# One sampled shift per image instead of one per pair, head products of the mixing matrix stacked in pairs, and stage times moved by one to three tiles

## The edit

The shift of an image is taken once, from 32 keys of each of its two neighbours (64 in a tile of their own, `k_sample`, loaded by six DMAs per image), in three units of six tiles instead of five units of up to four tiles of 128 keys per pair. The shift row is made once and stored to both q tiles. The eight products of the mixing matrix become four with two heads stacked on the partitions, and the product before them is split in two column groups. VectorE also keeps the largest reciprocal of the denominators, which goes into the flag. Stage times move by one to three tiles.

```diff
 CHUNK = 384
-SAMPLE = P
+SAMPLE = 64
 DEN_LIMIT = 1e30
+DEN_LOWEST = 1e-6
...
-def attend(nc, a, t_all, sample, worst=None):
+def attend(nc, a, t_all, sample, worst=None, worst_inverse=None):
...
         shift = [sb(f"shift{j}", [P, KT], F16) for j in range(2)]
-        rows = [sb(f"rows{j}", [KT, P], F16) for j in range(2)]
+        rows = [sb(f"rows{j}", [KT, P], F16) for j in range(1 if sample else 2)]
+        k_sample = sb("k_sample", [3 * CI, sample or 1], F16)
         s_ps = [ps(f"s_ps{b}", [P, 2, 512]) for b in range(2)]
...
         LCH = COLS // 4
+        HALF_HEADS = HEADS // 2 * C
         ident = sb("ident", [P, P])
         w_v2 = sb("w_v2", [P, HEADS * C])
-        qk_t = sb("qk_t", [C, HEADS, 2 * C])
+        qk_t = sb("qk_t", [P, HEADS // 2, 2 * C])
         gate, gate_b = sb("gate", [P, 2 * EXPERTS]), sb("gate_b", [P, 1])
...
         gram = sb("gram", [P, C])
-        gram_v = sb("gram_v", [C, HEADS * C])
+        gram_v = sb("gram_v", [P, HEADS // 2 * C])
         mix_m = sb("mix_m", [P, P])
...
         z_ready, t_written, t_saved, worst_done = sem("z_ready"), sem("t_written"), sem("t_saved"), sem("worst_done")
-        shift_set, rows_cast = sem("shift_set"), sem("rows_cast")
+        worst_i_done = sem("worst_i_done")
+        shift_set, rows_cast, sample_in = sem("shift_set"), sem("rows_cast"), sem("sample_in")
         row_in = [sem(f"row_in{j}") for j in range(2)]
...
         LOAD = 7 * 16
+        SAMPLE_LOAD = 6 * 16
         SBS = 2 * NSB
...
         KEYS = sample or CHUNK
-        score_units = [("score", tuple((t, 0) for t in range(u, min(u + 4, KT)))) for u in range(0, KT, 4)] if sample else \
+        TILES = KT // 3
+        score_units = [("score", tuple((t, 0) for t in range(u, u + TILES))) for u in range(0, KT, TILES)] if sample else \
                       [("score", ((t, c),)) for t in range(KT) for c in range(chunks)]
...
         UNITS = len(shift_units)
+        SHIFT_AT = (74, 80, 86, 92)
         plan = []
-        for j in range(2):
-            for u, (kind, what) in enumerate(shift_units):
-                plan.append((j * PAIR_TILES + 9 + 32 * u // UNITS, kind, (1 - j, u, what), "v"))
-        IN_AT, SUM_AT, CENTRE_AT, SQUARE_AT = (15, 63), (20, 68), (22, 70), (27, 76)
-        VAR_AT, RSTD_AT, NORM_AT, BACK_AT = (34, 83), (39, 88), (42, 93), (46, 98)
+        if sample:
+            plan += [(SHIFT_AT[u], kind, (0, u, what), "v") for u, (kind, what) in enumerate(shift_units)]
+        else:
+            for j in range(2):
+                for u, (kind, what) in enumerate(shift_units):
+                    plan.append((j * PAIR_TILES + 9 + 32 * u // UNITS, kind, (1 - j, u, what), "v"))
+        IN_AT, SUM_AT, CENTRE_AT, SQUARE_AT = (15, 65), (22, 72), (24, 74), (28, 78)
+        VAR_AT, RSTD_AT, NORM_AT, BACK_AT = (34, 84), (38, 89), (42, 94), (49, 98)
         for r in range(2):
             plan += [(BACK_AT[r] + 2 * i, "back", (r, i), "a") for i in range(NT // 3)]
-        plan += [(46, "gram", (), "v"), (49, "gram_v", (), "a"), (52, "mix", (), "v")]
-        plan += [(57 + 2 * c, "mixed", (c,), "v") for c in range(NCH)]
+        plan += [(48, "gram", (), "v"), (51, "gram_v", (), "a"), (55, "mix", (), "v")]
+        plan += [(58 + 2 * c, "mixed", (c,), "v") for c in range(NCH)]
         plan += [(104 + 2 * c, "logits", (c,), "v") for c in range(COLS // 2 // LCH)]
...
+            def load_sample(first, second):
+                for g, ki in enumerate((first, second)):
+                    keys = slice(g * (sample // 2), (g + 1) * (sample // 2))
+                    for r, part in enumerate(("qk_hi", "qk_lo", "qk_hi")):
+                        sp.dma_start(k_sample[r * CI:(r + 1) * CI, keys],
+                                     a[part][ki, 0, CI:2 * CI, 0:sample // 2]).then_inc(sample_in, 16)
             def store_row(j, casts):
-                sp.wait_ge(rows_cast, casts)
-                sp.dma_start(q[j][3 * CI:3 * CI + 1, :].rearrange("o (t i) -> o t i", i=P), rows[j][:, :]).then_inc(row_in[j], 16)
+                if casts is not None:
+                    sp.wait_ge(rows_cast, casts)
+                sp.dma_start(q[j][3 * CI:3 * CI + 1, :].rearrange("o (t i) -> o t i", i=P),
+                             rows[0 if sample else j][:, :]).then_inc(row_in[j], 16)
...
+                if sample:
+                    store_row(1, None)
                 load_feat(n)
-                store_row(1, n * 2 + 2)
+                if not sample:
+                    store_row(1, n * 2 + 2)
...
                 load_pair(0, next_image, image)
+                if sample:
+                    load_sample(image, next_image if after is None else after)
                 sp.wait_ge(read_v, n * L_V + (UNITS + upto("mixed")))
                 sp.dma_start(t_all[:, image, :], t_now[:, :]).then_inc(t_saved, 16)
-                store_row(0, n * 2 + 3)
+                store_row(0, n + 2 if sample else n * 2 + 3)
                 store_stage3(n, image, n * L_V + (UNITS + L_V), n * L_A + L_A)
...
+            if sample:
+                load_sample(0, 1)
             load_pair(1, 0, 1)
...
                     last = nc.tensor.matmul(bank[:, i * KEYS:(i + 1) * KEYS], q[j][0:3 * CI, t * P:(t + 1) * P],
-                                            k[j][0:3 * CI, c * KEYS:(c + 1) * KEYS], start=True, stop=True)
+                                            k_sample[:, :] if sample else k[j][0:3 * CI, c * KEYS:(c + 1) * KEYS],
+                                            start=True, stop=True)
             elif kind == "row":
...
                 pe.wait_ge(read_v, n * L_V + (UNITS + upto("gram")))
-                last = nc.tensor.matmul(bank[0:C, :], gram[:, :], w_v2[:, :], start=True, stop=True)
+                for g in range(2):
+                    last = nc.tensor.matmul(bank[g * C:(g + 1) * C, 0:HALF_HEADS], gram[:, :],
+                                            w_v2[:, g * HALF_HEADS:(g + 1) * HALF_HEADS],
+                                            start=True, stop=True, skip_group_check=True)
             elif kind == "mix":
                 pe.wait_ge(read_a, n * L_A + upto_a("gram_v"))
-                for h in range(HEADS):
+                for h in range(HEADS // 2):
                     last = nc.tensor.matmul(bank[:, 0:C], qk_t[:, h, :], gram_v[:, h * C:(h + 1) * C],
-                                            start=h == 0, stop=h == HEADS - 1)
+                                            start=h == 0, stop=h == HEADS // 2 - 1)
             elif kind == "mixed":
...
             for h in range(HEADS):
-                last = nc.tensor.matmul(y_ps[0][0:C, h * C:(h + 1) * C], w_k[:, h, :], w_q[:, h, :], start=True, stop=True)
+                g, at = divmod(h, HEADS // 2)
+                last = nc.tensor.matmul(y_ps[0][g * C:(g + 1) * C, at * C:(at + 1) * C], w_k[:, h, :], w_q[:, h, :],
+                                        start=True, stop=True, skip_group_check=True)
             last.then_inc(qk_t_ready, 1)
...
             pe.wait_ge(loaded[0], LOAD)
+            if sample:
+                pe.wait_ge(sample_in, SAMPLE_LOAD)
             for u, (kind, what) in enumerate(shift_units):
...
                         pe.wait_ge(row_in[1 - j], n * 16 + (j + 2) * 16)
+                        if sample and j == 0:
+                            pe.wait_ge(loaded[1], (n + 1) * LOAD)
                     scores(j if tp < PAIR_TILES - 2 else 1 - j, (tp + 2) % PAIR_TILES)
...
                                 pe.wait_ge(loaded[1 - j], (n + 1 + j) * LOAD)
+                                if sample:
+                                    pe.wait_ge(sample_in, n * SAMPLE_LOAD + 2 * SAMPLE_LOAD)
                             if unit[1] == "row" and unit[2][1] == len(score_units):
-                                pe.wait_ge(shift_set, n * 2 + (j + 2))
+                                pe.wait_ge(shift_set, n + 2 if sample else n * 2 + (j + 2))
                             wait_bank(pe, n, i)
...
             else:
-                out, src, func, args = gram_v[:, :], bank[0:C, :], ACT.Copy, {}
+                out, src, func, args = gram_v[:, :], bank[:, 0:HALF_HEADS], ACT.Copy, {}
             nc.scalar.activation(out, src, func, **args).then_inc(read_a, 1)
...
                 dve.wait_ge(row_in[j], stored)
+                if sample:
+                    dve.wait_ge(row_in[1], stored)
                 nc.vector.tensor_copy(rows[j][:, :], bank[0:KT, 0:P]).then_inc(read_v, 1)
...
                 nc.vector.memset(worst[:, :], 0.0).then_inc(worst_done, 1)
+                nc.vector.memset(worst_inverse[:, :], 0.0).then_inc(worst_i_done, 1)
             nc.vector.memset(ones[:, :], 1.0).then_inc(consts_set, 1)
...
                 last = nc.vector.tensor_copy(qk_t[:, :, h * C:(h + 1) * C],
-                                             y_ps[0][0:C, :].rearrange("d (h c) -> d h c", c=C))
+                                             y_ps[0][:, 0:HALF_HEADS].rearrange("d (h c) -> d h c", c=C))
```

(11 more changed lines are left out.)

## The program it belongs to

```python
q, k, v = proj(x, Wq, bq), proj(x, Wk, bk), proj(x, Wv, bv)        # (16, 2304, 32) each
kb, ka = [k[:1], k[:-1]], [k[1:], k[-1:]]                          # the neighbours; v likewise
attend(kk, vv) = softmax(q @ kk.T) @ vv @ Wz.T + bz
x = attend(kb, vb) + attend(ka, va) + x
t = tokens(x)
t = t + sum_h Q_h @ (K_h.T @ V_h)           # K, Q, V from layernorm(t); equal to n @ M,
                                            # M = sum_h Wq_h.T Wk_h (n.T n) Wv_h.T, n = layernorm(t)
t = t + experts(layernorm(t))               # softmax gate over tokens, top 8 tokens per expert
```

## Baseline

| what | value |
|---|---|
| time, median of three | 2165.85 us |
| profiled execution, its span | 2161.14 us, 2159.4 us |
| TensorE busy | 1926.6 us (89%) |
| ScalarE, GpSimd, VectorE busy | 1543.5 (71%), 1525.4 (71%), 1493.2 us (69%) |
| granted TensorE clock, mean of the span | 0.954 |
| the same from 200 to 2000 us | 0.98 |
| scores of one tile (eight products) at the full clock | 0.51 us |
| exponential of one tile, ScalarE | 0.81 us |
| denominators' reduction, VectorE | 288 of 2.81 us |
| reading of the sampled scores, VectorE L652 | 165 of 0.63 us, 103.9 us in all |
| maximum of the denominators, VectorE L730 | 97 of 0.34 us |

### Profiler output for the unedited kernel

How to read it: one execution, slowest core, us unless ns; L and a number is a source line. 1 busy time by engine, 2 the same in 40 slices (tenths; PEclk the granted TensorE clock), 3 DMA queues, 4 the chain that set the end, 5 groups by cost and what they waited for, 6 DMA issues and landing times. The chain is left out here.

```text
span 2159.4 us, 87147 instructions
## 1 busy us (share of the span) xinstructions
PE 1926.6 (89%) x34968; PEld 1104.9 (51%) x34968; DVE 1493.2 (69%) x1332; ACT 1543.5 (71%) x2243; POOL 1525.4 (71%) x818
## 2 busy tenths in 40 slices
PE   8499999999999999999999999989999999999666
PEld 4255555555555555555555555555555555555343
DVE  5467767676768677676767677767767676768654
ACT  6377777777777777777777777777877777777330
POOL 0077877777888878787778788877877787878210
PEclk9799999999999999999999999999999999999678
DMA  9701111111110111111111110111111111110365
GB/s 263 234 14 35 53 35 53 35 53 35 42 35 32 35 36 53 35 53 35 53 35 42 35 46 22 46 42 35 53 35 53 35 53 36 42 33 33 132 254 177
DMA packets 51121, 132.77 MB, mean 61 GB/s; under 512 B 10827, under 2 KB 11723, under 8 KB 49931
## 3 DMA queue, kind: packets, MB, share of 16 engines
q1 hardware_dynamic: 50459, 125.86, 19.0%
q10 hardware_dynamic: 240, 0.88, 0.1%
HBM read 77.89 MB, written 38.63 MB: 54 GB/s over the span
## 5 line engine op out<-in xcount | busy, mean ns | idle before, releaser
L619 POOL TENSOR_TENSOR sampled_acc_g<-sampled_acc_g,sampled_probs_g 128x768 f32<-128x768 f32 x672 | 1259.5, 1874 | 205.9 <-ACT sampled_probs_g L574 171.0
L768 DVE TENSOR_REDUCE sampled_acc_v<-sampled_probs_v 128x768 f32<-128x2304 f32 x288 | 809.0, 2809 | 274.3 <-PE sampled_y_ps L466 264.7
L445 PE MATMUL sampled_s_ps<-sampled_q,sampled_k 97*32 97x384 f16 x13840 | 900.0, 335 | 78.4 <-ACT sampled_probs_g L574 60.8
L574 ACT ACTIVATE sampled_probs_g<-sampled_s_ps 128x768 f32<-128x768 f32 x864 | 701.3, 812 | 210.7 <-PE sampled_s_ps L445 182.0
L574 ACT ACTIVATE sampled_probs_v<-sampled_s_ps 128x768 f32<-128x768 f32 x864 | 699.5, 810 | 175.9 <-PE sampled_s_ps L445 144.8
L445 PEld LDWEIGHTS sampled_s_ps<-sampled_q,sampled_k 97*32 97x32 f16 x13840 | 320.0, 97 | 403.4 <-ACT sampled_probs_g L574 199.3
L522 PE MATMUL sampled_y_ps<-sampled_probs_g,sampled_v 128*32 128x192 f32 x6912 | 452.2, 335 | 0.0
L522 PE MATMUL sampled_y_ps<-sampled_probs_v,sampled_v 128*32 128x192 f32 x6912 | 451.8, 336 | 0.0
L619 POOL TENSOR_TENSOR sampled_acc_g<-sampled_probs_g 128x768 f32<-128x768 f32 x96 | 175.3, 1826 | 192.4 <-ACT sampled_probs_g L574 192.4
L522 PEld LDWEIGHTS sampled_y_ps<-sampled_probs_g,sampled_v 128*32 128x32 f32 x6912 | 199.2, 112 | 123.6 <-issue 56.8
L522 PEld LDWEIGHTS sampled_y_ps<-sampled_probs_v,sampled_v 128*32 128x32 f32 x6912 | 199.0, 112 | 102.4 <-issue 29.8
(11 more groups left out here) (157 smaller groups left out, 1436.3 us busy)
## 6 DMA issues: line engine op xcount, KB each, us to landing
t_all<-sampled_t_now SPq DMA_DIRECT2D x17, 576.0 KB, 3.3
sampled_q<-qk_hi SPq DMA_DIRECT2D x66, 144.0 KB, 2.7
sampled_k<-qk_hi SPq DMA_DIRECT2D x66, 144.0 KB, 3.2
sampled_v<-v_scr SPq DMA_DIRECT2D x33, 288.0 KB, 3.8
x_in<-in_x SPq DMA_DIRECT2D x32, 288.0 KB, 4.5
sampled_feat<-in_x SPq DMA_DIRECT2D x32, 288.0 KB, 4.3
x_tok_scr<-sampled_x_tok SPq DMA_DIRECT2D x16, 576.0 KB, 4.9
out<-sampled_f_later SPq DMA_DIRECT2D x32, 288.0 KB, 4.3
```

Source lines behind the costliest of these rows:

```text
L445: last = nc.tensor.matmul(s_ps[t % 2][g * CI:(g + 1) * CI, b, 0:HALF], k[j][:, kt * P + g * CI:kt * P + (g + 1) * CI], q[j][:, cols], star ...
L574: nc.scalar.activation(probs_of(t).rearrange("p (b i) -> p b i", b=2), s_ps[t % 2][:, :, 0:HALF], ACT.Exp).then_inc(exp_done, 1)
L619: nc.gpsimd.tensor_tensor(acc[:, :], first, probs_of(t), ALU.add).then_inc(add_g, 2 if kt == 3 else 1)
L768: nc.vector.tensor_reduce(acc_v[done % BATCHES][:, :], probs_v[:, low:low + BATCH, :].rearrange("p r i -> p i r"), AX.X, ALU.add).then_inc ...
```

## Timing with the edit

The edit cost 3.8% of the run time.

The changed kernel takes 2250.5 us (median of four, 2238.71 to 2256.06) against 2166.48 us of the kernel before (median of four, 2163.38 to 2167.64): ratio 1.0383, 95% interval [1.034, 1.0426]. It is slower by 84 us, where 82 us of gain were forecast.

The account below looks back on a forecast made before the run. TensorE was taken to set the pace in tiles with an added unit, ScalarE in those without. Terms summed to 92 us; with some returning as waits for ScalarE and GpSimd, 82 us were counted: 2084 us, range 2045 to 2122.

Parts of the forecast that it names:

- less work on TensorE: In the loop over images: sampled scores save 24 us, mixing products 16, the split product before them 8; sum 48 us.
- two shorter waits: TensorE's back transposes wait less for the normalised tokens, 20 us; the forward transposes' 14.4 us go almost wholly, 12 us.
- a clock that falls less: Behind the long wait of the back transposes, a tile's scores speed up again: 0.8 us an image, 12 us.
- The failed step: On VectorE: 97 added maxima of 0.3 us against about 75 us less reading of samples; it has room.
- The rival that the prediction named: Shared sample of 32 keys each, or new lower limit, sets the flag; exact pass also runs, about 4200 us; slower: 0.04.
- a 0.3 us longer chain: VectorE's chain from tile 40's denominators to the normalised tokens gets 0.3 us longer by the new maximum.

## Review

### Why the prediction was wrong

The main cause: the change adds, 97 times, a maximum on VectorE (`worst_inverse`) that reads both operands from SBUF while GpSimd adds up its share of the denominators. Without this one operation the changed kernel takes 2059.3 us instead of 2250.5, and added alone to the kernel before it makes 2336.16 us of 2161.49.

Point by point, judged on the run without the maximum, which has all the rest of the change:

- The gain. A sum of 92 us was formed from less work on TensorE (48), two shorter waits (20 and 12) and a clock that falls less (12), and 82 us of it were counted. The rest of the change gained 102 us. The sampled scores fell from 62.6 to 18.1 us (28 had been expected to stay), the mixing products from 31.9 to 17.7, the split product before them from 17.2 to 10.4. The wait for the normalised tokens fell from 38.7 to 17.8 us between 200 and 2000 us (20 forecast, 21 measured) and the one of 14.4 us for t_now vanished. Its total came out near the 92 partly by luck: by the profiles TensorE's busy time fell by 84 us, where 60 were forecast for products and clock, and its idle time by only 20, since of the 35 us that the two waits lost some 15 came back as idle time elsewhere (10 had been taken off for that). The clock recovered at this place as forecast: behind the old waits of 2.6 us it had fallen in 8 of 15 images, behind the 1.2 us that are left it fell in none.
- The failed step: "VectorE gets 97 small maxima of 0.3 us and loses about 75 us of reading the samples; it has room". The maxima took 0.98 us in the mean, and the y_sum addition behind them rose from 0.69 to 1.56 us. The 0.3 us was borrowed from the maximum of the denominators (0.34 us), which has its second operand in PSUM. That was not the same kind of operation: put at nothing in the sum, the maximum cost 191 us. The profile before held the right neighbours: the y_sum addition, 128 x 192 with both operands in SBUF, took 689 ns in the mean and between 357 and 1052 from one to the next, and the token normalisation, of one fixed shape, between 1550 and 3030 (least, median, largest ns):

```profile
L740 DVE TENSOR_TENSOR sampled_y_sum<-sampled_y_sum,sampled_y_one x49: 357/532/1052, 123.7 to 2000.3; 128x192 f32<-128x192 f32 x49
...
L686 DVE TENSOR_TENSOR sampled_x_tok<-sampled_x_tok,sampled_rstd x32: 1550/2306/3030, 157.7 to 1978.5; 128x1152 f32<-128x1152 f32 x32
```

  That spread was waiting inside the busy time: with GpSimd's additions cut to 8 columns the same two operations took 357 to 368 and 1357 to 1360 ns.
- What makes it wait. With GpSimd's additions cut to 8 columns the maximum took 0.37 us and cost nothing measurable; with one operand taken from PSUM it took 0.354 us, GpSimd working in full. Both conditions are needed. The Trainium skill, "SBUF — State Buffer", section "Who interferes with whom", states this rule: a VectorE instruction with two SBUF inputs contends with a GpSimd instruction that reads SBUF, over a port pair that is an exclusive lock, and issue order decides who blocks. The traces agree in both directions. In the changed kernel 48 of 49 y_sum additions and 81 of 97 maxima started during a GpSimd addition and ended 0.21 to 0.36 us behind its end, while the tensor-tensor operations of the same size with an operand in PSUM kept to 0.33 to 0.37 us. And the only 32 of GpSimd's 768 additions that took 2.8 us instead of 1.8 are those that began while a token normalisation was under way; that one ended 1.14 us after the addition's start each time.
- "It has room" was read off VectorE's share (69%, and 69% after). Room on the average did not help an operation that stands ahead of what TensorE waits for. Comparing the changed kernel with and without the maximum, TensorE's waits for y_sum, the normalised tokens and t_now are 83.6, 51.6 and 14.7 us against 6.9, 19.0 and none: 124 us. TensorE's busy time for the same 34568 instructions is 1907.6 against 1842.4 us, 65 us more, as the clock falls to about half behind many of the waits (0.59 in the 4 us behind one of 2.15 us); its mean over the span is 0.936 against 0.965. Together that is 189 of the 196 us by which the two profiled executions differ.
- The chain to y_sum was not the only one. With the maximum moved behind the y_sum addition, TensorE's wait for y_sum fell from 75.8 to 4.1 us (200 to 2000 us) and the time only from 2250.5 to 2211.38 us: the token normalisation and t_now are behind it in VectorE's order as well, and TensorE's wait for the one stayed (45.1 and 46.2 us) and for the other rose from 12.9 to 26.5.
- The rival that the prediction named, that the flag would be set and the exact pass run as well, did not happen. The one that did could be priced from the profile before and had no place in the text: the forecast reckoned a 0.3 us longer chain at one of the three places that depend on it, and nothing at the out projection, which had had no wait because y_sum had only just been in time. Its weight loads, which run ahead of its products, already waited 47 times for y_sum in the kernel before (engine, line <- releaser: total us, times, longest us, 200 to 2000 us):

```profile
PEld sampled_y_ps L475 <- DVE sampled_y_sum L740: 16.0, 47, 0.4
```

### What to carry to other kernels

Where GpSimd and VectorE work side by side, sort VectorE's operations by where their inputs lie before costing a new one: an operation with two SBUF inputs has to be priced by one of its own kind in the trace, with its spread (least, median, largest), not by one of the same shape that reads PSUM. If the same quantity can be kept from an operand that is still in PSUM (here the smallest denominator instead of the largest reciprocal), that alone was worth 154 us of 191. An operation that only watches over the result belongs off the chain that TensorE waits for, but on an engine that works in a fixed order there may be no such place: behind the y_sum addition it cost 152 us still.

### What the runs showed of the hardware

- The waits chain into each other. The maximum, held by a GpSimd addition, was let through when that ended; the y_sum addition, the next operation with two SBUF inputs, then started 0.44 us into the following addition and had to sit out the rest of it. So 1.58 us became its typical length (median 1583 ns), against 532 in the kernel before and 526 in the changed kernel without the maximum. Put right behind the y_sum addition, the maximum took 1.63 us in the median and up to 1.99, which is 1.64 us more than its own 0.35, against the 1.88 us of a GpSimd addition.
- The GpSimd additions themselves did not get longer in the mean (1878 ns, 1874 before). The blocking goes the other way too, but as often in both kernels: 32 additions of 2.8 us, each begun during a token normalisation.
- A stop of TensorE can be paid twice: by itself, and by a granted clock that falls to the lower level (1.2 GHz) for a few microseconds behind it. In the changed kernel, from 200 to 2000 us, this followed none of 15 stops of 1.2 us at the out projection, 7 of 15 of 1.7 us, 13 of 15 of 2.2 us and all 14 of 3.2 us at the normalised tokens. One of the 3.2 us, in windows of the changed kernel that meet where the stop ends (us, PE, PEld, DVE, ACT, POOL busy, granted clock, DMA share, GB/s):

```profile
1024.00:1028.20 4.20, 1.00 (x26) 0.32 (x18) 4.05 (x4) 1.92 (x3) 4.04 (x3) 1.00 0.00 0
1028.20:1032.00 3.80, 3.80 (x55) 2.77 (x55) 2.76 (x2) 0.27 (x1) 1.61 (x1) 0.55 0.02 4
```

  Without the maximum, where the waits are 1.2 us and less at this place, the mean clock from 500 to 1500 us was 0.99 instead of 0.96.
